# Gram stage of a fused embedding, attention and mixture kernel: the low half of the turned z split off later, the symmetric block turned, hand-overs cut into pieces

## The chip, the cores and the metric

The kernel runs on one core of a Trainium2 chip. The metric is the device time of one execution in microseconds (us); lower is better. Before the change the median of three runs is 1134.87 us (1134.55 to 1137.13).

Each core has TensorE (PE in the profile, its weight loads PEld), VectorE (DVE), ScalarE (ACT), GpSimd (POOL) and SyncE (SP), which issues most transfers. Each engine works through its own instructions in order, and they meet at semaphores.

## The reference, cut to what matters

```python
h = tok(x)                                          # 4 images of 64x64x64: a 3x3 filter with weights made per pixel
h = concatenate([h, txt(x_txt)], axis=1)            # 4 x (4096 + 32) tokens of 64 values
h = h + attn(layernorm(h))
h = h + moe(layernorm(h)); h = h + retention(layernorm(h)); h = h + moe1(layernorm(h))

def attn(m):                                        # N = 4 sequences, L = 4128, 8 heads of 32
    mn = layernorm(m) * gamma + beta
    q, k, v = mn @ Wq, mn @ Wk, mn @ Wv
    g = sigmoid(mn @ Wg + bg)
    att = softmax(einsum('slhc,tlhc->sth', q, k) * scale, axis=1)     # over the 4 sequences
    return (einsum('sth,tlhc->slhc', att, v) * g) @ Wo + bo
```

The attention runs between the four sequences: its 4x4 scores for each head sum over all 4128 positions. So the kernel needs only the Gram matrix G = sum over positions of z z^T, where z is the 256-vector of one position (4 sequences of 64 values), and it is symmetric. The weights of the score then give, for each head, a mixed value matrix.

## The kernel before, in words

`hid` holds h in SBUF, as 128 partitions x 4 sequences x 33 tiles x 64 values. The attention goes over 11 groups g of three tiles each (`NG`, `TG`).

**The end of the embedding** (the PE, DVE and ACT programs from L1582, L1659 and L1744). For each image b, DVE makes seven terms, PE adds each in PSUM with an identity product (L1622, four quarters of 512 columns per term), and ACT copies the finished image of 2048 columns to `hid` in one instruction (`store`, L1771). DVE waits for all four copies (L1735), then sends `embed_done` (L1737), for which POOL (L1405) and the loads of the attention's weights (L1503) wait, and goes on with `attn_v`.

**The Gram stage.** The order is written out by hand. On DVE, step g (L787) does `ln_norm` of g+1 (L387, writes z), `var` of g+2 (L373, L374), `ln_stats` of g+3 (L364 to L367, sum, mean and centring) and `low` of g (L781). ACT (L1197) squares the centred values (L413), brings the turned z from PSUM to `sig` with gamma and beta (L1201) and rounds it to `ztH` (L1203). POOL raises the variance to the power -1/2 (L417). PE (L245) turns z (L254) and adds the group to G (L261), as two blocks of 128 rows and all 257 columns, the last one a column of ones. `low` subtracts `ztH` from `sig` and writes `ztL`, the part that the rounding lost. The centred values, `sig` and z have two buffers each.

**The hand-over** (L808 to L857 on DVE, L267 to L287 on PE). DVE takes G from PSUM, brings in gamma and beta and sends `gram_out` (L823). PE multiplies it by the key weights in two halves of four products (L275) and sends `x_ready` once, DVE multiplies by the query weights (L830) and sums over the channels (L832), PE sums over the partitions (L285), DVE makes the softmax and, in two pieces i, the mixed weights: product, rounded high half, low half (L853, L856, L857), each piece with `wmix_ready`.

**The mix.** For 44 steps k (four for each group) PE computes a gate (L301) and a mix (L315) of step k, and projects step k-1 (L326); ACT makes the sigmoid (L1227) and evacuates (L1234); DVE multiplies the two (`weigh`, L865) and adds the attention to `hid` (`add`, L872). `mix` of k waits for `weigh` of k-2, and the projection of k-1 for `weigh` of k-1. Between them run the norms of the next stage (L429 to L437) with POOL's part (L442 to L457).

## Time and profile before

| | before |
|---|---|
| runs (median of 3) | 1134.87 us |
| profiled execution, its own time | 1134.38 us |
| its span, first to last instruction | 1132.5 us |
| busy: PE, DVE, ACT, POOL | 986.5, 742.4, 440.4, 251.6 us |
| mean granted TensorE clock | 0.965 of 2.4 GHz |
| last term of the embedding to first norm of the Gram stage | 149.4 to 158.1 us |
| Gram loop, first to last norm | 158.1 to 206.6 us |
| hand-over, to the first product of the mix | 211.3 to 230.4 us |

Times in the rows are counted from the start of the span. A row of the timeline gives start, duration, engine, line and operation; what stands in brackets is how long the engine sat idle before it and whose work ended that. Instructions of one engine overlap by some tens of ns, so the distance of two starts, not the duration, is what one of them costs in a row.

### The profile page before, as it was taken

To read this page: it belongs to the slowest core of one execution; us is meant where nothing else is said; L and a number is where in the kernel's file an instruction comes from. 1 tells how busy PE (TensorE), PEld (TensorE's weight loads), DVE (VectorE), ACT (ScalarE), POOL (GpSimd) and SP (SyncE) were. 2 spreads that over 40 slices of the span, in tenths; PEclk is the share of its full clock that TensorE was granted. 3 is DMA by queue.
4 is the path that set the end of the run, shared out by engine and by line. 5 is a ranking of instruction groups with operands and counts; after the bars stand their busy time and mean duration, and the time that the engine had idled before them with its cause. 6 is when DMAs were issued, how large, how long until landed. Compare 5 with 4: busy or idle time off the path is not lost. (4 is left out here: it accounts for less than half of the span.)

```text
span 1132.5 us, 18048 instructions
## 1 busy us (share of the span) xinstructions
PE 986.5 (87%) x7189; PEld 586.2 (52%) x7189; DVE 742.4 (66%) x1366; ACT 440.4 (39%) x641; POOL 251.6 (22%) x172
## 2 busy tenths in 40 slices
PE   2689967689999988999998699999769999999996
PEld 0234445467777654444444377777634444444442
DVE  1799959644443657676767488888756666666652
ACT  1010035323333344545454123232246565656653
POOL 1000024234543441000000143444221222111100
PEclk9699989889999999999999799999979999999999
DMA  8876030000000000000000000000055555585554
GB/s 184 196 168 136 0 88 1 0 4 1 1 1 2 1 28 1 1 1 1 1 1 1 0 29 29 29 29 15 1 120 131 125 126 126 128 183 122 128 115 104
DMA packets 42178, 66.69 MB, mean 59 GB/s; under 512 B 30800, under 2 KB 32816, under 8 KB 40304
## 3 DMA queue, kind: packets, MB, share of 16 engines
q1 hardware_dynamic: 41600, 64.89, 25.5%
q8 instruction: 58, 0.95, 0.4%
q10 hardware_dynamic: 432, 0.59, 0.2%
q14 instruction: 24, 0.20, 0.1%
q0 software_dynamic: 64, 0.07, 0.0%
HBM read 60.14 MB, written 5.36 MB: 58 GB/s over the span
## 5 line engine op out<-in xcount | busy, mean ns | idle before, releaser
L417 POOL TENSOR_TENSOR ln_rs<-ln_ve,nhalf 128x12 f32<-128x12 f32 x44 | 101.4, 2304 | 328.7 <-DVE ln_ve L374 227.9
L1343 ACT ACTIVATE hc<-ps 128x768 f32<-128x768 f32 x176 | 133.0, 808 | 78.2 <-PE ps L605 78.0
L605 PE MATMUL ps<-zc,gw1x 64*64 64x384 f32 x1408 | 132.9, 493 | 9.2 <-DVE zc L1061 9.2
L616 PE MATMUL ps<-hc,gw 64*64 64x384 f32 x1408 | 129.2, 482 | 0.0
L1061 DVE SCALAR_TENSOR_TENSOR zc<-ztm,cS 128x768 f32<-128x768 f32 x88 | 99.7, 1147 | 42.1 <-DMA cS<-router_weights 39.8
L1010 DVE TENSOR_TENSOR hc<-hact,ps 128x768 f32<-128x768 f32 x88 | 83.8, 953 | 55.3 <-PE ps L541 34.2
L1622 PE MATMUL ps<-ring,ident 128*128 128x512 f32 x224 | 99.1, 603 | 5.5 <-DVE ring L1718 2.5
L865 DVE TENSOR_TENSOR zs<-sig,ps 128x768 f32<-128x768 f32 x44 | 42.0, 954 | 93.6 <-PE ps L315 90.1
L1309 ACT ACTIVATE hact<-ps,fb 128x768 f32<-128x768 f32 x88 | 74.5, 898 | 53.4 <-PE ps L531 53.4
L616 PEld LDWEIGHTS ps<-hc,gw 64*64 64x64 f32 x1408 | 53.8, 133 | 59.7 <-issue 55.6
L605 PEld LDWEIGHTS ps<-zc,gw1x 64*64 64x64 f32 x1408 | 50.0, 133 | 60.8 <-issue 58.9
L442 POOL TENSOR_TENSOR lnbuf<-hid,ln_mean 128x768 f32<-128x768 f32 x21 | 31.6, 1506 | 200.0 <-DVE ln_mean L430 200.0
L1622 PEld LDWEIGHTS ps<-ring,ident 128*128 128x128 f32 x224 | 43.0, 194 | 61.0 <-issue 52.5
L1437 POOL TENSOR_TENSOR rot<-rA,rB 128x512 f32<-128x512 f32 x33 | 48.5, 1470 | 100.7 <-DVE rB L1114 100.7
L315 PE MATMUL ps<-ztH,wmH 128*128 128x384 f32 x176 | 64.7, 368 | 4.9 <-DVE wmL L857 4.9
L550 PE MATMUL ps<-hc,fw 128*64 128x384 f32 x352 | 67.6, 504 | 0.3 <-DVE hc L1010 0.3
L531 PE MATMUL ps<-ztm,fw 64*128 64x384 f32 x352 | 64.0, 483 | 0.7 <-DVEq L895 0.7
L1227 ACT ACTIVATE sig<-ps,bgc 128x768 f32<-128x768 f32 x44 | 39.8, 904 | 63.0 <-PE ps L301 60.8
L1718 DVE TENSOR_TENSOR ring<-rows,wdyn 128x2048 f32<-128x2048 f32 x28 | 62.6, 2285 | 1.2 <-PE ps L1622 1.1
L315 PE MATMUL ps<-ztL,wmH 128*128 128x384 f32 x176 | 60.0, 341 | 0.0
L315 PE MATMUL ps<-ztH,wmL 128*128 128x384 f32 x176 | 59.5, 338 | 0.0
L413 ACT ACTIVATE lnbuf<-lnbuf 128x768 f32<-128x768 f32 x44 | 37.0, 840 | 42.0 <-DVE lnbuf L367 27.1
(232 smaller groups left out, 1705.8 us busy)
## 6 DMA issues: line engine op xcount, KB each, us to landing
cS<-router_weights SPq DMA_DIRECT2D x88, 384.0 KB, 8.8
rows<-in_x_rows_dram SPq DMA_DIRECT2D x24, 528.0 KB, 11.3
tabc<-in_tables_dram SPq DMA_DIRECT2D x11, 384.0 KB, 3.0
out_dram<-hid SPq DMA_DIRECT2D x8, 384.0 KB, 10.8
xch<-in_x_dram SPq DMA_DIRECT2D x2, 1024.0 KB, 9.8
lnbuf<-in_x_dram SPq DMA_DIRECT2D x2, 1024.0 KB, 21.2
wdyn<-dynamic_weights SPq DMA_DIRECT2D x8, 144.0 KB, 3.2
out_dram<-hid SPq DMA_DIRECT2D x4, 256.0 KB, 3.7
```

Source lines behind the costliest of these rows:

```text
L315: mm = pe.matmul(ps[:, 2 + 2 * (k % 2) + h, 0:TW], w[:, 2 * i + h, pair, P * mc:P * mc + P], z[:, g, pair, :], start=(n == 0), stop=(n == 5))
L417: p.tensor_tensor(ln_rs[:, par], ln_ve[:, par], nhalf[:, :], ALU.pow).then_inc(S(ph + "rs_ready"), 1)
L531: mm = pe.matmul(ps[:, 2 * (u % 2) + h, 0:TW], fw1[half[h], P * e:P * e + P], ztm[half[h], par, c, :], start=True, stop=True)
L550: mm = pe.matmul(ps[half[h], 6, 0:TW], fw2[:, e, :], hc[:, u % 4, h, :], start=False, stop=(e == 3), skip_group_check=True)
L605: mm = pe.matmul(ps[half[f], 2 * (u % 2) + h, 0:TW], gw1x[half[h], P * e + 64 * f:P * e + 64 * f + 64], zc[half[h], k, :], start=True, sto ...
L616: mm = pe.matmul(ps[half[h], ZX + r, 0:TW], gw2[half[r], e, :], hc[half[r], u % 4, h, :], start=(e == 0), stop=(e == 7), skip_group_check= ...
L1010: v.tensor_tensor(hc[:, u % 4], hact[:, u % 4], ps[:, 4:6, 0:TW], ALU.mult).then_inc(S("mhc_ready"), 1)
L1061: v.scalar_tensor_tensor(zc[:, k:k + 2, :], ztm[:, par, q // 4, :].unsqueeze(1).to_broadcast([P, 2, TW]), 1.0, cS[:, q // 4, e:e + 2, :], ...
L1309: s.activation(hact[:, u % 4], ps[:, b:b + 2, 0:TW], ACT.Gelu, bias=fb1[:, e:e + 1]).then_inc(S("mh_act"), 1)
L1343: s.activation(hc[:, u % 4], ps[:, b:b + 2, 0:TW], ACT.Relu).then_inc(S("xh_act"), 1)
L1622: mm = pe.matmul(ps[:, base + q, :], ident[:, :], ring[:, k % RING, 8 * q:8 * q + 8, :], start=(n == 0), stop=(n == NTERM - 1))
L1718: return v.tensor_tensor(buf, rows[:, u, i, :, j:j + WW], wdyn[:, u, 3 * i + j, :].unsqueeze(1).to_broadcast([P, CP, WW]), ALU.mult)
```

## The change

- ACT writes the turned z of each group to a buffer of its own, `za[:, g]`, instead of `sig[:, par]`. `za` lies at the same addresses as `ztL`, so `low` works in place. `low` leaves the Gram loop: groups 0 and 1 are done between `gram_out` and the query product, groups 2 to 10 in the mix, one ahead of `weigh(k)` for each k divisible by 4. PE waits for `zt_split` before the gate of each group.
- Of G's second block only columns 128 to 256 are summed. The missing block is the transpose of a part of the first: DVE copies it (`upper`), PE turns it, DVE reads it back, so the block's three parts are three instructions instead of two.
- `x_ready` comes after each half of the key product; DVE's query product and channel sum are done half by half.
- The mixed weights come in four pieces instead of two, each for one half mc of the channels.
- The last image is copied in four quarters; DVE's statistics of groups 0 and 1 start at the first, and the order at the start of `attn_v` is statistics 0 and 1, variances 0 and 1, `embed_done`, norm 0, statistics 2.

```diff
+            upper = sb("upper", [P, P], F32, attn)
+            unsplit = ExitStack()
+            with unsplit:
+                za = sb("za", [P, NG, 2, TW], F32, unsplit)
             ztL = sb("ztL", [P, NG, 2, TW], F32R, attn)
...
-                        mm = pe.matmul(ps[:, m, 0:B * D + 1], z[0:rows_, t, P * m:P * m + P], z[0:rows_, t, :],
+                        mm = pe.matmul(ps[:, m, P * m:B * D + 1], z[0:rows_, t, P * m:P * m + P], z[0:rows_, t, P * m:B * D + 1],
...
+            pe.wait_ge(S("upper_out"), 1)
+            pe.transpose(ps[:, 3, 0:P], upper[:, :], ident[:, :]).then_inc(S("lower_mm"), 1)
...
-            mm.then_inc(S("x_ready"), 1)
+                mm.then_inc(S("x_ready"), 1)
...
+                if k % 4 == 0:
+                    pe.wait_ge(S("zt_split"), g + 1)
...
-                if k in (0, 2):
-                    pe.wait_ge(S("wmix_ready"), k // 2 + 1)
+                if k < 4:
+                    pe.wait_ge(S("wmix_ready"), k + 1)
...
-                low(g, par)
+            image(0)
             ln_stats(v, "a", 0, 0)
+            image(1)
+            ln_stats(v, "a", 1, 1)
             var(0, 0)
-            ln_stats(v, "a", 1, 1)
+            var(1, 1)
+            v.wait_ge(S("embed_out"), B + 3)
+            v.wait_ge(S("txt_put"), 16 * B)
+            v.sem_inc(S("embed_done"), 1)
             ln_norm(v, "a", 0, 0)
-            var(1, 1)
             ln_stats(v, "a", 2, 0)
...
+            v.tensor_copy(upper[:, :], ps[:, 0, P:2 * P]).then_inc(S("upper_out"), 1)
...
+            v.scalar_tensor_tensor(gS[:, 0], ps[:, 0, 0:B * D].rearrange("p (b d) -> p b d", b=B), gcol, gamma(B), ALU.mult, ALU.mult)
+            v.scalar_tensor_tensor(gS[:, 1, 2:4], ps[:, 1, P:2 * P].rearrange("p (b d) -> p b d", b=2), gcol, gamma(2), ALU.mult, ALU.mult)
+            v.wait_ge(S("lower_mm"), 1)
+            link(v.scalar_tensor_tensor(gS[:, 1, 0:2], ps[:, 3, 0:P].rearrange("p (b d) -> p b d", b=2), gcol, gamma(2), ALU.mult, ALU.mult))
...
+            low(0)
+            low(1)
...
             for h in range(2):
+                v.wait_ge(S("x_ready"), h + 1)
...
+                ins = v.tensor_reduce(part[:, 32 * h:32 * h + 32], prodX[:, 4 * h:4 * h + 4, :].rearrange("p m (h c) -> p (m h) c", c=HC), X, ALU.add)
+            ins.then_inc(S("part_ready"), 1)
...
             for i in range(2):
+                for mc in range(2):
+                    hd = slice(HEADS // 2 * mc, HEADS // 2 * mc + HEADS // 2)
+                    cols = slice(P * mc, P * mc + P)
...
             for k in range(NK):
+                if k % 4 == 0 and k // 4 + 2 < NG:
+                    low(k // 4 + 2)
                 weigh(k)
...
-                if late(g, 2):
-                    s.wait_ge(S("zt_split"), g - 1)
-                s.activation(sig[:, par], ps[:, 2 + 2 * par:4 + 2 * par, 0:TW], ACT.Identity, bias=aff[:, 1:2], scale=aff[:, 0:1]).then_inc(S("za_ready"), 1)
+                s.activation(za[:, g], ps[:, 2 + 2 * par:4 + 2 * par, 0:TW], ACT.Identity, bias=aff[:, 1:2], scale=aff[:, 0:1]).then_inc(S("za_ready"), 1)
...
+            def store_quarters(b):
+                for q in range(4):
+                    s.wait_ge(S("quarter_summed"), q + 1)
+                    s.activation(hid[:, b, 8 * q:8 * q + 8, :], ps[:, 4 * (b % 2) + q, :].rearrange("p (c w) -> p c w", w=WW), ACT.Copy).then_inc(S("embed_out"), 1)
```

## Rows read from the trace of the kernel before

**Rows 1.** Timeline of DVE, one turn of the Gram loop (start, duration, what).

```profile
172.41 0.95 DVE L387 TENSOR_TENSOR zs<-lnbuf,ln_rs 128x768 f32<-128x768 f32 x1
...
174.26 0.17 DVE L374 TENSOR_SCALAR ln_ve<-ln_var 128x12 f32<-128x12 f32 x1
...
175.53 0.96 DVE L367 TENSOR_TENSOR lnbuf<-hid,ln_mean 128x768 f32<-128x768 f32 x1
176.40 0.95 DVE L781 TENSOR_TENSOR ztL<-sig,ztH 128x768 fp32r<-128x768 f32 x1
```

**Rows 2.** Timeline of DVE, norms of groups 0, 1, 9 and 10.

```profile
158.13 0.96 DVE L387 TENSOR_TENSOR zs<-lnbuf,ln_rs 128x768 f32<-128x768 f32 x1 [0.42 <-POOL ln_rs L417]
...
162.68 0.96 DVE L387 TENSOR_TENSOR zs<-lnbuf,ln_rs 128x768 f32<-128x768 f32 x1
...
201.58 0.95 DVE L387 TENSOR_TENSOR zs<-lnbuf,ln_rs 128x768 f32<-128x768 f32 x1
...
203.51 0.95 DVE L781 TENSOR_TENSOR ztL<-sig,ztH 128x768 fp32r<-128x768 f32 x1
206.62 0.96 DVE L387 TENSOR_TENSOR zs<-lnbuf,ln_rs 128x768 f32<-128x768 f32 x1 [2.16 <-POOL ln_rs L417]
```

**Rows 3.** Timeline of POOL, the powers of groups 0 and 10.

```profile
155.80 2.29 POOL L417 TENSOR_TENSOR ln_rs<-ln_ve,nhalf 128x12 f32<-128x12 f32 x1 [4.26 <-DVE ln_ve L374]
...
203.68 2.91 POOL L417 TENSOR_TENSOR ln_rs<-ln_ve,nhalf 128x12 f32<-128x12 f32 x1 [2.59 <-DVE ln_ve L374]
```

**Rows 4.** Source view of line 417 (min/median/max duration in ns).

```profile
L417 POOL TENSOR_TENSOR ln_rs<-ln_ve,nhalf x44: 2268/2273/2910, 155.8 to 1066.0; 128x12 f32<-128x12 f32 x44
```

**Rows 5.** Timeline of all engines, the other long power.

```profile
623.77 0.95 DVE L387 TENSOR_TENSOR lnbuf<-lnbuf,ln_rs 128x768 f32<-128x768 f32 x1
623.94 2.91 POOL L417 TENSOR_TENSOR ln_rs<-ln_ve,nhalf 128x12 f32<-128x12 f32 x1 [5.05 <-DVE ln_ve L374]
```

**Rows 6.** Timeline of all engines, end of the embedding.

```profile
149.38 1.88 ACT L1771 ACTIVATE hid<-ps 128x2048 f32<-128x2048 f32 x1 [22.16 <-PE ps L1622]
151.41 0.14 POOL L1407 MEMSET zs<- 128x3 f32 x2 [114.66 <-DVEq L1737]
151.43 0.95 DVE L364 TENSOR_REDUCE ln_sum<-hid 128x12 f32<-128x768 f32 x1 [11.87 <-ACT hid L1771]
```

**Rows 7.** Page, part 5: the embedding's sums on PE (busy, mean ns).

```profile
L1622 PE MATMUL ps<-ring,ident 128*128 128x512 f32 x224 | 99.1, 603 | 5.5 <-DVE ring L1718 2.5
```

**Rows 8.** Timeline of PE: Gram sums, key product, first mix, first projection.

```profile
178.99 2.77 PE L261 MATMUL ps<-zs 128*128 128x257 f32 x12
...
215.29 3.00 PE L275 MATMUL ps<-wk,gramS 64*128 64x256 f32 x16 [2.39 <-DVE gramS L823]
...
230.36 0.69 PE L315 MATMUL ps<-ztH,wmH 128*128 128x384 f32 x1 [4.89 <-DVE wmL L857]
...
236.95 0.87 PE L326 MATMUL ps<-zs,wo 128*64 128x384 f32 x4
```

**Rows 9.** Timeline of DVE: query product, channel sum, first mixed weights.

```profile
218.43 2.48 DVE L830 TENSOR_TENSOR prodX<-ps,wq 128x1024 f32<-128x1024 f32 x2 [3.20 <-PE ps L275]
220.94 2.29 DVE L832 TENSOR_REDUCE part<-prodX 128x64 f32<-128x2048 f32 x1
...
227.09 1.23 DVE L853 TENSOR_TENSOR prodX<-wv,attS 128x1024 f32<-128x1024 f32 x1
```

**Rows 10.** Timeline of DVE in the mix, ahead of the weigh of step 8.

```profile
262.20 0.56 DVE L872 TENSOR_TENSOR hid<-hid,ps 128x384 f32<-128x384 f32 x1 [0.26 <-PE ps L341]
265.27 0.95 DVE L865 TENSOR_TENSOR zs<-sig,ps 128x768 f32<-128x768 f32 x1 [2.52 <-PE ps L315]
```

**Rows 11.** Timeline of POOL in the same stretch.

```profile
267.38 2.29 POOL L417 TENSOR_TENSOR ln_rs<-ln_ve,nhalf 128x12 f32<-128x12 f32 x1 [6.63 <-DVE ln_ve L437]
```

**Rows 12.** Windows: busy us of PE, PEld, DVE, ACT, POOL; granted clock; DMA.

```profile
177.30:182.10 4.80, 3.48 (x18) 2.80 (x18) 4.70 (x8) 2.51 (x4) 2.27 (x1) 1.00 0.00 0
...
230.30:233.10 2.80, 2.74 (x9) 2.75 (x10) 2.73 (x4) 0.00 (x0) 0.00 (x0) 0.50 0.02 6
```

More of the change, by code:

```diff
@@ L777, in attn_v, with low, image @@
         def attn_v(v, once):
-            def low(g, par):
+            def low(g):
                 v.wait_ge(S("z1h_ready"), g + 1)
-                v.tensor_tensor(ztL[:, g], sig[:, par], ztH[:, g].bitcast(F32), ALU.subtract).then_inc(S("zt_split"), 1)
+                v.tensor_tensor(ztL[:, g], za[:, g], ztH[:, g].bitcast(F32), ALU.subtract).then_inc(S("zt_split"), 1)
+            def image(g):
+                v.wait_ge(S("embed_out"), B - 1 + min(4, (TG * g + TG - 1) // 8 + 1))
             def var(g, par):
@@ L815, in attn_v @@
             gS = gramS[:, :, :].rearrange("p m (b d) -> p m b d", b=B)
-            for m in range(2):
-                ins = v.scalar_tensor_tensor(gS[:, m], ps[:, m, 0:B * D].rearrange("p (b d) -> p b d", b=B), gcol, gam[:, :].unsqueeze(1).to_broadcast([P, B, D]), ALU.mult, ALU.mult)
-            link(ins)
+            gamma = lambda n: gam[:, :].unsqueeze(1).to_broadcast([P, n, D])
+            v.scalar_tensor_tensor(gS[:, 0], ps[:, 0, 0:B * D].rearrange("p (b d) -> p b d", b=B), gcol, gamma(B), ALU.mult, ALU.mult)
+            v.scalar_tensor_tensor(gS[:, 1, 2:4], ps[:, 1, P:2 * P].rearrange("p (b d) -> p b d", b=2), gcol, gamma(2), ALU.mult, ALU.mult)
+            v.wait_ge(S("lower_mm"), 1)
+            link(v.scalar_tensor_tensor(gS[:, 1, 0:2], ps[:, 3, 0:P].rearrange("p (b d) -> p b d", b=2), gcol, gamma(2), ALU.mult, ALU.mult))
             for m in range(2):
@@ L823, in attn_v @@
             v.tensor_tensor(gramS[:, :, :], gramS[:, :, :], ps[:, 2, 0:256].unsqueeze(1).to_broadcast([P, 2, 256]), ALU.add).then_inc(S("gram_out"), 1)
-            v.wait_ge(S("attw_in"), 16 * 10)
-            v.wait_ge(S("x_ready"), 1)
+            low(0)
+            low(1)
             v.wait_ge(S("attw_in"), 16 * 10)
             link = once
-            v.wait_ge(S("x_ready"), 1)
             for h in range(2):
+                v.wait_ge(S("x_ready"), h + 1)
                 link(v.tensor_tensor(prodX[:, 4 * h:4 * h + 4, :].rearrange("p (s r) c -> p r s c", r=2), ps[:, 4 + 2 * h:6 + 2 * h, :].rearrange("p r (s c) -> p r s c", s=2),
                                      wq2[:, :].unsqueeze(1).unsqueeze(1).to_broadcast([P, 2, 2, 256]), ALU.mult))
-            v.tensor_reduce(part[:, :], prodX[:, :, :].rearrange("p m (h c) -> p (m h) c", c=HC), X, ALU.add).then_inc(S("part_ready"), 1)
+                ins = v.tensor_reduce(part[:, 32 * h:32 * h + 32], prodX[:, 4 * h:4 * h + 4, :].rearrange("p m (h c) -> p (m h) c", c=HC), X, ALU.add)
+            ins.then_inc(S("part_ready"), 1)
             v.wait_ge(S("att_ready"), 1)
@@ L1198, in high @@
                 s.wait_ge(S("z1_turned"), g + 1)
-                if late(g, 2):
-                    s.wait_ge(S("zt_split"), g - 1)
-                s.activation(sig[:, par], ps[:, 2 + 2 * par:4 + 2 * par, 0:TW], ACT.Identity, bias=aff[:, 1:2], scale=aff[:, 0:1]).then_inc(S("za_ready"), 1)
+                s.activation(za[:, g], ps[:, 2 + 2 * par:4 + 2 * par, 0:TW], ACT.Identity, bias=aff[:, 1:2], scale=aff[:, 0:1]).then_inc(S("za_ready"), 1)
                 s.wait_ge(S("za_ready"), g + 1)
-                s.activation(ztH[:, g], sig[:, par], ACT.Copy).then_inc(S("z1h_ready"), 1)
+                s.activation(ztH[:, g], za[:, g], ACT.Copy).then_inc(S("z1h_ready"), 1)
             def step(g, par, ahead, far):
@@ L1622, in add_terms @@
                         mm = pe.matmul(ps[:, base + q, :], ident[:, :], ring[:, k % RING, 8 * q:8 * q + 8, :], start=(n == 0), stop=(n == NTERM - 1))
-                    mm.then_inc(S("term_used"), 1)
+                        if b == B - 1 and n == NTERM - 1:
+                            mm.then_inc(S("quarter_summed"), 1)
+                    if b < B - 1 or n < NTERM - 1:
+                        mm.then_inc(S("term_used"), 1)
             conv(0)
@@ L1734, in _ @@
                     term.then_inc(S("term_ready"), 1)
-            v.wait_ge(S("embed_out"), B)
-            v.wait_ge(S("txt_put"), 16 * B)
-            v.sem_inc(S("embed_done"), 1)
             attn_v(v, once)
@@ L1779, in _ @@
             conv(1)
-            for b in range(1, B):
+            for b in range(1, B - 1):
                 store(b)
+            store_quarters(B - 1)
             attn_s(s)
```

15 lines of the change are left out of this document (7 added, 8 removed).

## The prediction, made before the changed kernel was run

> **What bounds the kernel now.** I read the page first, for the shares. PE is the busiest engine, but the change touches only a stretch of some 85 us in which PE is not always the limit, so what counts is who ends the waits there. I then read the timelines of DVE, POOL, ACT and PE over that stretch, and last the windows with the granted clock.
>
> In the Gram loop DVE works without a gap. From the norm of group 1 to that of group 9 there are eight turns in 38.90 us [rows 2], so 4.86 us each, and the window of one turn shows DVE 4.70 of 4.80 us busy and PE 3.48 [rows 12]. DVE is the bound. Behind it stands a second chain that is nearly as long: norm, variance, POOL's power, next norm. In a turn the small variance step begins 1.85 us after the norm and takes 0.17 [rows 1]. POOL starts 0.08 us later, which agrees with group 10, where the power starts 2.10 us after the norm of group 9 [rows 2, 3]. The power takes 2.27 us (median of 44) [rows 4], and a norm that waits for it starts 0.04 us after its end: 155.80 + 2.29 against 158.13 [rows 2, 3]. That chain is 2.10 + 2.27 + 0.04 = 4.41 us a turn, only 0.45 under DVE's own 4.86. After the loop, each engine waits for the other in turn up to the first product of the mix, and from there PE is without gaps.
>
> **1. `low` leaves the loop.** DVE's turn loses one start-to-start distance, 0.87 us (as from 175.53 to 176.40) [rows 1], and would be 3.99. The power's chain takes over at 4.41. So a turn gains 0.45, not 0.87, and eight turns gain 3.6 us. What is late next is the norm, waiting about 0.4 us for POOL in each turn. ACT's square is ready: centring ends 4.08 us after the norm [rows 1], the square some 0.9 later, and the variance that reads it would begin at 4.41 + 0.87 = 5.28; ACT is busy 2.51 us a turn [rows 12].
>
> The last turn (norm 9 to norm 10) is 5.04 us now, since the power there takes 2.91 instead of 2.27 us [rows 2, 3]. It began 0.17 us after a `low`. The only other power of 2.91 us began 0.17 us after another DVE tensor_tensor with two SBUF inputs [rows 5]; all the rest began beside a reduce or a PSUM operation or an idle DVE. With `low` gone nothing runs on DVE when this power begins, so I take 4.41: a gain of 0.6 (bounds 0 and 0.64). The Trainium skill (SBUF — State Buffer, "SBUF: two separate sides") says that VectorE and GpSimd share a port pair as an exclusive lock, which a VectorE operation with two SBUF inputs takes and for whose end the other waits. The two long powers agree with that half. The other half, that a VectorE operation which comes second waits for the whole GpSimd instruction, does not show: centring starts at 175.53, within the power that began near 174.5, and runs 0.96 us, no longer than DVE's other operations of this size [rows 1].
>
> **2. The start.** The last term is summed in four quarters of two matmuls, 99.1 us / 224 = 0.44 us each [rows 7], so a quarter every 0.88, and the last one ends at 149.38 [rows 6]. The first is ready at about 146.75. ACT copies 2048 columns in 1.88 us [rows 6]; a quarter lies between a proportional 0.47 and a full 1.88, and I take 0.6, near the first since most of such an instruction's time goes by columns. DVE wakes 0.17 us after a copy's end (151.26 to 151.43) [rows 6], at 147.55. Two statistics of 2.1 us each end at 151.8. ACT has stored the last quarter at 150.0 and squares group 0 at once and group 1 from 151.8 to 152.65, so the two variances end at 153.9. Here the change adds a wait: `embed_done` is behind them, so POOL's memset and first power, and SP's weight loads behind the same semaphore, start near 154.0 instead of 151.4. The loads have 50 us of slack before PE needs them, so they cost nothing. Power 0 runs from about 154.1 to 156.4, norm 0 at 156.45 instead of 158.13. From norm 0 to norm 1 it is 4.55 us now [rows 2], and `var(1)`, 1.06 (1.85 + 0.08 - 0.87 of the norm) [rows 1], has moved ahead, so 3.49: norm 1 at 159.95 instead of 162.68. Power 1 (156.5 to 158.8, or 159.4 if norm 0 lengthens it) is in time. Gain 2.7 us. Bounds: 1.7 if POOL's part decides also at norm 1, 3.9 if all moved with the first quarter.
>
> **3. The narrow block.** Twelve matmul instructions of 257 columns take 2.77 us [rows 8], 0.23 each. Six of them shrink to 129 columns: 0.12 each if time goes by columns, 0.23 if weight loads bound them. The turning of z, six instructions of 128 columns with weight loads of the same size, takes 3.48 - 2.77 = 0.71 us [rows 8, 12], 0.12 each, so I take 0.12: 0.67 us less in each group, hidden in all but the last, where it lies on the path. Gain 0.67 (bounds 0 and 0.7). Against it DVE gets a 128x128 copy and one more instruction for the block, by 128-column neighbours 0.2 and 0.15 us. PE's turn of the copy is over before DVE has done the blocks that need no turning. Cost 0.35 (bounds 0.2 and 0.8, the latter if DVE waits for PE).
>
> **4. The key product.** Now `gram_out` is at 215.25, the product ends at 218.29, DVE begins at 218.43 and ends at 223.23 [rows 8, 9]. After it, lows 0 and 1 fill 1.8 us of a wait of 3.20 us that stands there now [rows 9], so they are free, and end as the first half arrives (215.29 + 1.55). DVE begins near 216.97, and the two products and two half sums take 2 x 1.26 + 1.14 + 1.22 = 4.9 us against 4.8 now. End at 221.85: gain 1.4 us (bounds 0.9 and 1.6).
>
> **5. The mixed weights.** One piece of three operations takes from 227.09 to the start of the mix at 230.36 [rows 8, 9], 3.2 us. Operations of 1024 and 768 elements take 1.23 and 0.95 us [rows 9, 10], so 512 take 0.67, and a half piece (0.71 + 0.46 + 0.60) about 1.8. The mix starts 1.95 after the softmax instead of 3.27. But four pieces take 7.25 us instead of 6.3, and behind them stands low 2 (0.87) before the first weigh, which so starts at 8.1 and ends at 9.05. PE has its two mixes done at 8.55 and must wait for it: projection 0 at 9.1, against 236.95 - 227.09 = 9.86 now [rows 8]. Gain 0.75 (bounds 0 and 1.3). Of the clock: the mix starts at 1.2 GHz (0.50 in 230.3 to 233.1) [rows 12], and I leave its length as it is.
>
> **6. The lows in the mix.** Nine of 0.87 us. Ahead of the weigh of step 8 DVE sits idle for 2.52 us and PE ends the wait [rows 10]; the low goes in there, and the add of the earlier step is ahead of it. Cost 0; if that cover were gone, 9 x 0.87 = 7.8 us. POOL is idle at that point too (6.63 us before 267.38) [rows 11], so nothing meets there.
>
> **Sum.** 3.6 + 0.6 + 2.7 + 0.67 - 0.35 + 1.4 + 0.75 = 9.4 us. The profiled execution took 1134.38 us (span 1132.5, and 1.9 around it), so the changed one would take 1125.0; the median of the runs is 0.5 above it, so about 1125.5. All behind the mix's start moves forward as a block, since PE bounds the mix.
>
> **The rivals.**
> (a) *The power takes 2.9 us in every turn*, now that norms wait on it. Then the chain is 5.05 a turn, nine turns lose 5.8 of the gain, and the time is 1131.3. For it: two of 44 took 2.91. Against: power 0, whose norm also waited with DVE idle, took 2.29 [rows 3]. Chance 0.04.
> (b) *The lows in the mix are not hidden.* Should POOL be in an instruction of up to 2.3 us when a low comes, and the low wait for it, it would end 2.3 + 0.9 = 3.2 us after the add, 0.7 past the idle 2.52, so some 6 us over nine; in full series they cost 7.8. Time 1131.5 to 1133.3. Against: POOL's idle stretch [rows 11]. The lock of the page on SBUF named above would make this, were POOL busy there. Chance 0.04.
> (c) *The start gives little*, because `embed_done` sits behind both variances and ACT squares late: 1.5 to 2.7 less, or PE's narrow products cost as much as wide ones, 0.67 less. Time 1127 to 1129. Chance 0.13.
> (d) *Slower: the clock.* PE is less busy in the loop (2.8 of 4.4 us instead of 3.48 of 4.86), and the mix now starts with a stop before projection 0. PE ran at the half clock from 230.3 to 233.1 after idling [rows 12]. If the stop-and-go holds 1.2 GHz well into the mix, each step costs about 3 us more (two steps took 6.6 us from 230.36 to 236.95, 2.8 of them at the half clock [rows 8, 12], so 5.2 at the full one, and a projection comes on top); from the fourth such step on the change loses, five would give 1140.5. In the loop alone the half clock would make PE's 2.8 us into 5.6 a turn, over the 4.41, and eat the 9 to 10 us, no more. Against: the loop keeps 1.00 with 1.4 us idle in each turn [rows 12]. The Trainium skill (TensorE: Matmul & The Clock Gate, "What's actually happening") says that the clock is halved by default and released by activity, and so speaks against thinning PE's work; at the idle share of this loop the trace shows no fall. Chance 0.02 in the mix, 0.02 in the loop alone (about 1135).
>
> **The numbers.** The forecast gets 0.75. The likeliest time is 1125.5. Its own bounds sum to about -3 and +2.5, as few of them come together; (c) reaches to 1129. The range 1122.0 to 1129.3 leaves out (a), (b) and (d), 0.12, and a little of the tails. About 0.3% (3.4 us) is what a measurement of this kernel tells from no change: faster by more is the forecast, (c) and half of (a) and (b), 0.92; the rest of these and the loop's clock are the same, 0.06; slower 0.02.
>
> **What would show it.** Right: norms 4.41 us apart, each idle 0.4 before it with POOL's power as its releaser; power 10 at 2.27; norm 1 near 160.0 and norm 10 near 199.7; DVE's query product about 1.7 us after `gram_out`; a wait of PE of about 0.5 us before projection 0; no longer wait of PE in the mix. Wrong: powers of 2.9; norms over 4.6 apart; PE waiting for DVE before a projection of step 4, 8 and on; a clock of 0.50 in the loop; the stages after the mix longer than before by more than 1 us.

## The result, and the profile after

The changed kernel takes 1124.26 us (median of 4 runs, 1123.45 to 1124.79) against 1135.70 us for the kernel before (4 runs, 1134.55 to 1137.13): ratio 0.9895, 95% interval 0.9883 to 0.9907. The forecast was 1125.5 (1122.0 to 1129.3). The profiled execution took 1124.79 us, where the sum of the parts gave 1125.0. Its span fell from 1132.5 to 1123.0 us.

The interval lies below 1, so the change is a gain of about 1%. All of it lies between the embedding and the first projection of the mix. The embedding's last sum ends at 149.38 us before [rows 6] and at 150.19 us after, through an earlier part of the kernel that the change doesn't touch; in the other runs below it ends anywhere from 149.32 to 150.79. So I count from there, not from the start of the span. The stages, in us:

| | before | forecast | after |
|---|---|---|---|
| embedding's last sum to norm 0 | 8.75 | 7.07 | 6.77 |
| norm 0 to norm 1 | 4.55 | 3.49 | 3.38 |
| norm 1 to norm 10 | 43.94 | 39.69 | 39.69 |
| norm 10 to key product | 8.67 | 8.35 | 8.04 |
| key product to channel sum (the small matmuls behind `part`) | 7.99 | 6.6 | 7.11 |
| channel sum to mixed weights | 3.81 | 3.81 | 3.38 |
| mixed weights to projection 0 | 9.86 | 9.1 | 9.04 |
| sum | 87.57 | 78.1 | 77.41 |
| projection 0 to the end | 895.55 | 895.55 | 895.40 |

The sum is 10.16 us shorter; the later start takes 0.81 back.

The start, from the timeline of all engines after (start, duration, engine, line, operation, then the idle time before it and its releaser):

```profile
147.61 0.60 ACT L1794 ACTIVATE hid<-ps 128x512 f32<-128x512 f32 x1 [19.58 <-PE ps L1644]
148.24 0.95 DVE L372 TENSOR_REDUCE ln_sum<-hid 128x12 f32<-128x768 f32 x1 [7.87 <-ACT hid L1794]
...
150.19 0.60 ACT L1794 ACTIVATE hid<-ps 128x512 f32<-128x512 f32 x1 [0.26 <-PE ps L1644]
...
154.42 0.17 DVE L382 TENSOR_SCALAR ln_ve<-ln_var 128x12 f32<-128x12 f32 x1
154.54 0.14 POOL L1429 MEMSET zs<- 128x3 f32 x2 [116.99 <-DVEq L815]
154.64 4.53 POOL L425 TENSOR_TENSOR ln_rs<-ln_ve,nhalf 128x12 f32<-128x12 f32 x2
156.96 0.96 DVE L395 TENSOR_TENSOR zs<-lnbuf,ln_rs 128x768 f32<-128x768 f32 x1 [2.37 <-POOL ln_rs L425]
```

A quarter is copied in the estimated 0.60 us. DVE starts 1.95 us ahead of the last quarter, does all four steps of two groups without a gap, and then everything hangs on POOL, which was let go only at 154.54. Its second power begins 0.06 us ahead of norm 0, and neither is longer for it (2.27 and 0.96 us).

The loop, in DVE's timeline, and the source view of POOL's power:

```profile
164.75 0.96 DVE L395 TENSOR_TENSOR zs<-lnbuf,ln_rs 128x768 f32<-128x768 f32 x1 [0.33 <-POOL ln_rs L425]
169.16 0.96 DVE L395 TENSOR_TENSOR zs<-lnbuf,ln_rs 128x768 f32<-128x768 f32 x1 [0.32 <-POOL ln_rs L425]
```

```profile
L425 POOL TENSOR_TENSOR ln_rs<-ln_ve,nhalf x44: 2267/2271/2905, 154.6 to 1056.6; 128x12 f32<-128x12 f32 x44
```

Norms are 4.41 us apart where they were 4.86 [rows 2], and the wait before each is on POOL. That is the second chain of the forecast. The power takes its 2.27 us.

The hand-over, in the timeline of PE:

```profile
175.30 2.14 PE L265 MATMUL ps<-zs 128*128 128x257 f32 x12
...
208.07 3.78 PE L281 MATMUL ps<-wk,gramS 64*128 64x256 f32 x16 [2.11 <-DVE gramS L842]
...
215.18 0.64 PE L291 MATMUL ps<-part,ones 64*128 64x32 f32 x8 [0.57 <-DVE part L851]
...
220.50 0.69 PE L323 MATMUL ps<-ztH,wmH 128*128 128x384 f32 x1 [3.98 <-DVE wmL L880]
...
227.60 0.87 PE L334 MATMUL ps<-zs,wo 128*64 128x384 f32 x4 [0.23 <-DVE zs L888]
```

and in the windows (length, then busy us of PE, PEld, DVE, ACT, POOL; granted clock; DMA):

```profile
204.00:206.00 2.00, 1.08 (x4) 0.44 (x3) 1.81 (x7) 0.13 (x1) 0.72 (x1) 1.00 0.00 0
206.00:208.00 2.00, 0.00 (x0) 0.00 (x0) 1.93 (x6) 0.00 (x0) 0.00 (x0) 0.67 0.00 0
208.00:210.00 2.00, 1.93 (x10) 1.58 (x12) 1.75 (x3) 0.00 (x0) 0.00 (x0) 0.50 0.00 0
```

The windows of the kernel before, around the start of its key product at 215.29:

```profile
215.00:216.00 1.00, 0.71 (x6) 0.67 (x8) 0.23 (x1) 0.00 (x0) 0.00 (x0) 1.00 0.00 0
216.00:217.00 1.00, 1.00 (x8) 0.82 (x8) 0.00 (x0) 0.00 (x0) 0.00 (x0) 0.56 0.00 0
```

The group's products shrank from 2.77 [rows 8] to 2.14 us. The key product became longer, 3.78 us against 3.00 [rows 8]: it now runs wholly at 1.2 GHz, and the clock fell in 206 to 208 us, where PE did nothing. The last idle stretch ahead of it is 2.11 us; in the kernel before it was 2.39 [rows 8], and there the clock fell only at 216.1 us, 0.8 us into the product. The small matmuls behind it are the other way round: 0.64 us at full clock, where they took 1.06 at half clock before.

### The profile page after: what moved, and what is told of

Read it like the earlier page. It is cut to its first block and busy times, and to the rows that moved or that the text cites. A ratio compares the mean times of both kernels' runs of the same rounds, so it can differ in the third digit from the quotient of the medians.

```text
span 1123.0 us, 18062 instructions
## 1 busy us (share of the span) xinstructions
PE 979.7 (87%) x7190; PEld 582.8 (52%) x7190; DVE 743.3 (66%) x1375; ACT 440.1 (39%) x644; POOL 251.3 (22%) x172
```

## The experiments

Each edit is against the changed kernel. One table holds all stages (same columns as above; "tail" is projection 0 to the end), ahead of the verdicts one by one. The kernel before ran beside each group: 1135.69 us beside e1 to e4, 1137.66 beside f1 to f4, 1135.97 beside g1 to g3, 1136.87 beside g4.

| | median us | ratio, 95% | to norm 0 | norm 0-1 | norm 1-10 | to key | to sum | to weights | to proj. 0 | tail |
|---|---|---|---|---|---|---|---|---|---|---|
| after | 1124.26 | 0.9895, 0.9883-0.9907 | 6.77 | 3.38 | 39.69 | 8.04 | 7.11 | 3.38 | 9.04 | 895.40 |
| e1 | 1130.05 | 0.9945, 0.9925-0.9965 | 6.77 | 3.38 | 43.94 | 9.56 | 7.11 | 3.37 | 8.62 | 895.61 |
| e2 | 1130.97 | 0.9950, 0.9934-0.9965 | 6.77 | 3.38 | 44.79 | 9.53 | 7.11 | 3.38 | 8.58 | 895.53 |
| e3 | 1126.07 | 0.9913, 0.9889-0.9936 | 6.77 | 3.38 | 39.68 | 8.20 | 7.11 | 3.37 | 9.03 | 895.45 |
| e4 | 1129.08 | 0.9944, 0.9924-0.9964 | 10.63 | 3.38 | 39.69 | 8.05 | 7.10 | 3.38 | 9.04 | 895.56 |
| f1 | 1124.41 | 0.9883, 0.9860-0.9906 | 5.81 | 3.39 | 39.69 | 8.05 | 7.11 | 3.38 | 9.09 | 895.89 |
| f2 | 1124.28 | 0.9881, 0.9855-0.9906 | 6.78 | 5.44 | 35.80 | 8.04 | 6.52 | 3.37 | 9.97 | 897.66 |
| f3 | 1128.07 | 0.9922, 0.9893-0.9951 | 6.78 | 3.38 | 39.69 | 8.05 | 8.82 | 3.81 | 9.12 | 895.80 |
| f4 | 1130.69 | 0.9938, 0.9916-0.9961 | 6.78 | 3.38 | 39.69 | 8.05 | 7.11 | 3.38 | 10.99 | 899.45 |
| g1 | 1124.62 | 0.9895, 0.9875-0.9914 | 6.78 | 3.38 | 39.69 | 8.05 | 6.50 | 3.39 | 9.69 | 896.97 |
| g2 | 1124.96 | 0.9896, 0.9876-0.9917 | 6.77 | 3.38 | 39.68 | 8.04 | 6.51 | 3.38 | 9.04 | 897.76 |
| g3 | 1123.42 | 0.9893, 0.9862-0.9924 | 5.81 | 3.38 | 39.69 | 7.89 | 7.11 | 3.39 | 8.81 | 895.55 |
| g4 | 1123.25 | 0.9876, 0.9859-0.9893 | 5.82 | 3.39 | 39.70 | 7.90 | 7.04 | 3.39 | 8.17 | 895.41 |

Up to the mixed weights, stages that an edit doesn't touch repeat to 0.02 us, so a difference of 0.1 us can be read there. The stage to projection 0 moves by up to 0.08 us with the clock (f1, f3), and the tail, in which no edit lies, takes 895.4 to 895.9 us in most runs but up to 899.45 in f4. The totals carry about 2 us of uncertainty.

**e1: the lows back in the loop.**

```diff
@@ step of the Gram loop, behind ln_stats
+                low(g)
@@ attn_v, behind gram_out
-            low(0)
-            low(1)
@@ the mix
-                if k % 4 == 0 and k // 4 + 2 < NG:
-                    low(k // 4 + 2)
```

> The changed kernel with all eleven lows back at the end of their loop steps, nothing else undone. Theory (the power's chain of 4.41 us bounds the changed loop, DVE's own 4.86 the old one): norms 4.86 us apart from norm 1 to norm 9, the last turn 5.04 with a power of 2.91 us, norms without a wait for POOL; 8 x 0.45 + 0.63 = 4.2 us lost in the loop, and some 0.2 us won back where low 2 stood ahead of the first weigh: about 1128.3 against the changed kernel's 1124.3. Rival (low was worth its whole 0.87 us in each turn): 9 us lost, 1133. Rival (the loop is bound by PE or ACT): no loss, 1124.

Norms 1 to 10 take 43.94 us again, to the hundredth what they took before: 4.25 us is what moving `low` gives in the loop. The last power, in POOL's timeline, is long again:

```profile
196.12 2.27 POOL L425 TENSOR_TENSOR ln_rs<-ln_ve,nhalf 128x12 f32<-128x12 f32 x1 [2.59 <-DVE ln_ve L382]
200.99 2.91 POOL L425 TENSOR_TENSOR ln_rs<-ln_ve,nhalf 128x12 f32<-128x12 f32 x1 [2.60 <-DVE ln_ve L382]
```

The run lost 5.8 us in all, more than that. PE's timeline shows from where:

```profile
176.31 2.13 PE L265 MATMUL ps<-zs 128*128 128x257 f32 x12
180.45 0.92 PE L258 MATMUL ps<-ident,zs 128*128 128x128 f32 x6 [2.01 <-DVE zs L395]
181.16 3.81 PE L265 MATMUL ps<-zs 128*128 128x257 f32 x12
...
204.94 1.49 PE L258 MATMUL ps<-ident,zs 128*128 128x128 f32 x6 [2.20 <-DVE zs L395]
```

The narrow products with the old 4.86 us turn leave PE idle for 2.01 us in a turn at full clock, and from 171 to 195 us its clock falls in every second turn. In the loop that is hidden, but the last group runs at half clock and the key product comes 1.52 us late (9.56 against 8.04). The kernel before had 1.38 us idle a turn and the changed one has 1.56, and the clock falls in neither. Rival (d)'s mechanism is real, then, though this change does not set it off.

**e2: the low right behind the variance**, so that it is under way when the power begins.

```diff
@@ step, behind var
+                if g >= 1:
+                    low(g - 1)
@@ the same removals as in e1, and low(NG - 1) behind the loop
```

> As the kernel with the lows in the loop, but each low stands right behind the variance, so that it begins just before POOL's power does, as at 203.51 in the trace of before; the low of a group comes one step later there. DVE has the same work. Theory (a tensor_tensor with two SBUF inputs that is under way on DVE keeps POOL's power from starting): every power takes 2.9 us instead of 2.27, the chain norm, variance, power, norm becomes 2.10 + 2.91 + 0.04 = 5.05 us, longer than DVE's 4.86, so norms are 5.05 apart and the time is about 1.7 us above the kernel with the lows at the end of the step. Rival (the 2.91 us of two powers is something else, a fetch or chance): powers stay at 2.27, norms 4.86 apart, the same time as that kernel.

The timelines of DVE and POOL, one turn:

```profile
176.32 0.95 DVE L789 TENSOR_TENSOR ztL<-za,ztH 128x768 fp32r<-128x768 f32 x1
```

```profile
176.50 2.91 POOL L425 TENSOR_TENSOR ln_rs<-ln_ve,nhalf 128x12 f32<-128x12 f32 x1 [2.14 <-DVE ln_ve L382]
181.54 2.91 POOL L425 TENSOR_TENSOR ln_rs<-ln_ve,nhalf 128x12 f32<-128x12 f32 x1 [2.14 <-DVE ln_ve L382]
```

All eight powers from that of group 3 on take 2.91 us instead of 2.27, and norms are 5.05 us apart, the figure of rival (a). Norms 1 to 10 take 0.85 us more than in e1, not the 1.7 expected: the first turn, whose power meets a reduce, takes 4.41 us, and the last takes 5.04 in e1 as well. So what makes a power long is the DVE operation with two SBUF inputs that it meets at its start, and nothing of its own. With the lows gone from there, rival (a) has no cause.

**e3: the block wide again**, without the copy and the turn.

```diff
-   mm = pe.matmul(ps[:, m, P * m:B * D + 1], ..., z[0:rows_, t, P * m:B * D + 1],
+   mm = pe.matmul(ps[:, m, 0:B * D + 1], ..., z[0:rows_, t, :],
-   pe.wait_ge(S("upper_out"), 1)
-   pe.transpose(ps[:, 3, 0:P], upper[:, :], ident[:, :]).then_inc(S("lower_mm"), 1)
```

> The changed kernel with both blocks of the Gram matrix summed over all 257 columns, without the copy, its turn and the third part. Theory (the narrow block pays only behind the last norm, 0.6 us, and costs DVE 0.35): Gram sums of 2.77 us in each group and 2.96 in the last, 0.6 us later there, 0.35 won behind it, norms still 4.41 us apart: 0.3 us slower in this stretch, about 1124.5. A second effect to look for: PE is busier in the loop and has no turn between, so its clock may fall later or earlier than at 207 us, where it fell in the changed kernel; if it stays at 2.4 GHz into the key product, that product takes 3.0 us or less instead of 3.78 and the two effects cancel. Rival (PE's work bounds the turn): norms further apart than 4.41, some us slower.

The products take 2.96 us in the last group, and norm 10 to key product 8.20 us against 8.04. The narrow block is worth 0.16 us net in the trace, half of the forecast's 0.67 - 0.35 (g3 shows where the other half is). The totals (1126.07 and 1124.26, their intervals overlapping) can't tell 0.16 us from none. The key product runs at half clock here too, though PE is idle for only 0.93 us a turn; so the thinner loop isn't the cause of that.

**e4: the last image stored and read whole**, in the new order of the start.

```diff
-   v.wait_ge(S("embed_out"), B - 1 + min(4, (TG * g + TG - 1) // 8 + 1))
+   v.wait_ge(S("embed_out"), B)
-   for b in range(1, B - 1):
-       store(b)
-   store_quarters(B - 1)
+   for b in range(1, B):
+       store(b)
@@ PE's increments and the wait ahead of embed_done go back to whole images
```

> The changed kernel with the last image copied in one instruction of 1.88 us, the new order of the statistics and variances kept. Theory (the start is worth some 2 us at norm 0, and the new order without the quarters is worth nothing or less, since embed_done stands behind both variances): statistics begin 2.05 us after PE's end, variances end 6.35 after it, norm 0 at about 10.9 us after PE's end, against 6.8 in the changed kernel and 8.75 before; norm 1 follows at 3.4. So 3 to 4 us slower than the changed kernel, about 1128. Rival (the order alone gave the gain): norm 0 at 8 us or less after PE's end, 1 us slower.

Norm 0 comes 10.63 us behind the last sum instead of 6.77, so the quarters are worth 3.86 us. The new order alone costs 1.88 us there (10.63 against 8.75) and gives 1.17 back at norm 1. The cost is POOL, released at 158.28 us in this run:

```profile
157.17 0.95 DVE L381 TENSOR_REDUCE ln_var<-lnbuf 128x12 f32<-128x768 f32 x1
158.15 0.17 DVE L382 TENSOR_SCALAR ln_ve<-ln_var 128x12 f32<-128x12 f32 x1
158.28 0.14 POOL L1429 MEMSET zs<- 128x3 f32 x2 [120.85 <-DVEq L815]
```

**f1: `embed_done` ahead of the two variances**, the wait that this order added.

```diff
+   v.wait_ge(S("embed_out"), B + 3)
+   v.wait_ge(S("txt_put"), 16 * B)
+   v.sem_inc(S("embed_done"), 1)
    var(0, 0)
    var(1, 1)
-   (the same three lines)
```

> The changed kernel with embed_done sent as soon as the last quarter is stored and the statistics of groups 0 and 1 are issued, ahead of the two variances instead of behind them. Theory (the new place of embed_done costs the start about 1 us, since POOL's first power begins 0.1 us after it, at 154.64, though the variance of group 0 is ready at 153.53): first power 1.0 us earlier, norms 0 and 1 each 1.0 to 1.1 earlier after PE's last sum, all behind moved forward by that: about 1 us faster than the changed kernel. Rival (the second variance or the second power sets norm 1): norm 0 earlier, norm 1 where it was, same time.

POOL's first power now begins behind the first variance alone:

```profile
152.23 0.14 POOL L1429 MEMSET zs<- 128x3 f32 x2 [114.09 <-DVEq L813]
...
154.28 4.53 POOL L425 TENSOR_TENSOR ln_rs<-ln_ve,nhalf 128x12 f32<-128x12 f32 x2 [1.92 <-DVE ln_ve L382]
156.60 0.96 DVE L395 TENSOR_TENSOR zs<-lnbuf,ln_rs 128x768 f32<-128x768 f32 x1 [1.41 <-POOL ln_rs L425]
```

Norm 0 comes at 5.81 instead of 6.77 us: 0.96 won for three moved lines, and g3 and g4 show the same 5.81 and 5.82. The total of this run doesn't show it: its embedding ended 0.60 us later, and the tail took 0.49 more.

**f2: a loop in another order**, so that the variance comes later in the turn and its power has slack: norm g+1, centring g+3, sum g+4, variance g+3.

```diff
-   if far is not None:
-       var(far, par)
-   if g + 3 < NG:
-       ln_stats(v, "a", g + 3, 1 - par)
+   if g + 3 < NG:
+       next(parts[g + 3], None)
+   if g + 4 < NG:
+       parts[g + 4] = ln_stats_parts(v, "a", g + 4, par)
+       next(parts[g + 4])
+   if g + 3 < NG:
+       var(g + 3, 1 - par)
@@ ahead of the loop: the sum of group 3 and the variance of group 2
```

> The changed kernel with another order on DVE in the loop: norm of g+1, centring of g+3, sum of g+4, variance of g+3, so that a whole turn lies between a variance and its norm. Work and instructions are the same. Theory (in the changed loop POOL's power bounds the turn at 4.41 us, and DVE's own work would allow 3.99): norms 3.99 us apart without a wait for POOL; the way to norm 1 is 2.1 us longer, as a sum and a variance stand ahead of it, the last turn is 2.4; norm 10 about 3.3 us earlier, the kernel 3 us faster than the changed one. Rival (ACT's square is late for the variance, or PE's sums bound): norms still 4.3 or more apart, no gain or a loss.

DVE is the bound again, and no norm of the loop waits for POOL until the last; the nine powers from that of group 2 on start beside a norm, are all long, and it doesn't matter before the last:

```profile
169.72 0.96 DVE L395 TENSOR_TENSOR zs<-lnbuf,ln_rs 128x768 f32<-128x768 f32 x1
...
173.82 0.96 DVE L395 TENSOR_TENSOR zs<-lnbuf,ln_rs 128x768 f32<-128x768 f32 x1
```

```profile
169.90 2.91 POOL L425 TENSOR_TENSOR ln_rs<-ln_ve,nhalf 128x12 f32<-128x12 f32 x1 [1.18 <-DVE ln_ve L382]
```

Turns take 4.10 us instead of 4.41. The expected 3.99 is missed by 0.1, about what the variance waits for ACT's square, which was part of the rival; the last turn takes 3.12 instead of 2.4. The work that fills the pipeline costs 2.06 us at norm 1, so 1.83 is left at norm 10, not the 3.3 expected. The key product began at full clock (2.94 us), 0.59 more won. Then 0.93 is lost in the first mixes, which ran at half clock longer, and 2.26 in the tail. The total is the same as without it.

**f3: the key product handed over whole.**

```diff
-                mm.then_inc(S("x_ready"), 1)
+            mm.then_inc(S("x_ready"), 2)
```

> The changed kernel with x_ready sent only after both halves of the key product (DVE's halves stay). Theory (the handing over in halves lets DVE begin 1.7 us earlier, at 210.26 where the product ends at 211.85): DVE's first query product begins 0.1 us after the product's end, the sum over the channels ends 1.7 us later, about 1.7 us slower. Rival (the lows or the halves of DVE's work take the time, not the wait): 0.3 us or less.

DVE's first query product begins when the product is done, at half clock 3.90 us behind its start (2.19 with two pieces):

```profile
208.15 3.78 PE L281 MATMUL ps<-wk,gramS 64*128 64x256 f32 x16 [2.11 <-DVE gramS L842]
...
212.05 1.23 DVE L849 TENSOR_TENSOR prodX<-ps,wq 128x1024 f32<-128x1024 f32 x1 [2.22 <-PE ps L281]
```

Handing over in two is worth 1.71 us here, and 0.43 more because the small matmuls come while the clock is up (0.64 instead of 1.07 us); projection 0 is 2.24 us later in all.

**f4: the mixed weights in two pieces**, as before.

```diff
-   for mc in range(2):
-       (three operations on half of the columns), wmix_ready + 1
+   (three operations on all columns), wmix_ready + 2
```

> The changed kernel with the mixed weights made in two pieces of 1024 elements as before. Theory (four pieces start the mix 1.3 us earlier, and DVE's later end gives 0.5 of it back): mix starts 3.3 us after the softmax instead of 1.95, DVE is done with the weights 0.8 us earlier and PE doesn't wait ahead of its first projection, which comes 9.9 us after the softmax instead of 9.04: 0.8 us slower. Rival (the clock comes back at the same moment whatever the start, so an earlier start buys only products at the half clock): 0.5 us or less.

Projection 0 comes 1.95 us later, where 0.8 was expected. In the windows the clock is at half until 227.5 us:

```profile
223.00:225.00 2.00, 2.00 (x7) 2.00 (x7) 1.86 (x3) 0.00 (x0) 0.00 (x0) 0.50 0.03 8
225.00:227.00 2.00, 2.00 (x9) 1.56 (x10) 1.69 (x3) 0.00 (x0) 1.43 (x14) 0.50 0.00 0
```

The mix starts at 222.3, so it has 5.2 us of half clock; the kernel before, with the same two pieces, had 2.8 (230.36 to 233.2) and took 9.86. By my estimate the 2.4 us between them cost 1.2, and the pieces themselves the other 0.8. The tail is 4.05 us longer, with no edit in it. The part that I can place is the start of the first moe stage, where in each run PE waits 2.2 us for ACT. PE's timeline behind that wait:

```profile
411.80 0.89 PE L476 MATMUL ps<-ident,mz 128*128 128x128 f32 x3 [2.23 <-ACT ztm L1281]
...
413.11 2.52 PE L539 MATMUL ps<-ztm,fw 64*128 64x384 f32 x8
```

The same eight products take 1.45 us in the changed kernel, behind the same wait of 2.24 us:

```profile
409.48 0.55 PE L476 MATMUL ps<-ident,mz 128*128 128x128 f32 x3 [2.24 <-ACT ztm L1284]
...
410.23 1.45 PE L539 MATMUL ps<-ztm,fw 64*128 64x384 f32 x8
```

From the first gelu to the last it is 208.6 us in f4 and f2, 208.2 in g1 and 210.4 in g2, against 206.6 to 206.7 in the kernel before, the changed kernel and all other runs. In each of the four the windows at 404 to 420 us show a fall of the clock; in g2 it is at 0.50 from 412 to 420. So the same wait sometimes costs 1.5 to 3.7 us in this stage (g2 has 2.4 of its 3.7 left at the end); what decides it is left open. Of the rest of f4's longer tail, 0.8 us lies just behind this stage, at 614 to 623 us of the changed kernel's time, and 0.7 behind 824 us; their causes are left open.

**g1: PE kept at work ahead of the key product**, by eight products that nothing reads.

```diff
+            for _ in range(8):
+                pe.matmul(ps[:, 7, 0:P], ident[:, :], ident[:, :], start=True, stop=True, ...)
             pe.wait_ge(S("gram_out"), 1)
```

> After the change, with eight small products (128x128, nothing reads them) on TensorE between the cross product and the key product, where it otherwise waits 2.11 us for the finished Gram. The clock theory: the key product took 3.78 us here instead of 3.00 because the granted clock stood at 0.50 from 207 us on, and it stood there because TensorE was idle before; kept busy, it stays at 1.00, the key product takes some 2.9 us, the first query product begins 0.5 us earlier (2.19 to about 1.7 us behind the start of the key product), the partition sum 0.5 to 0.9 us earlier, projection 0 as much: total 0.5 to 1.0 us below the kernel after. The rival (the longer key product comes from the two hand-overs, or the clock falls by itself after the loop): key product 3.8 us as before, no gain, and the eight products may hold the key product up by a few tenths.

```profile
205.97 1.95 PE L277 MATMUL ps<-ident 128*128 128x128 f32 x16
208.25 2.00 PE L283 MATMUL ps<-wk,gramS 64*128 64x256 f32 x16 [0.33 <-DVE gramS L844]
210.17 1.98 PE L288 MATMUL ps<-gw,ones 128*128 128x512 f32 x4
214.75 0.64 PE L293 MATMUL ps<-part,ones 64*128 64x32 f32 x8 [2.60 <-DVE part L853]
```

The key product takes 2.00 us instead of 3.78, so the clock was the whole of its added length. The channel sum comes only 0.61 us earlier, since DVE, with its two lows until 209.9, is now the later one. But PE, done sooner, is now idle for 2.60 us behind it, the clock falls at 215 us instead of 220, and the first mixes lose 0.65 of it. The gap was only moved.

**g2: the same, and fourteen more ahead of the mix.**

```diff
+                if k == 0:
+                    for _ in range(14):
+                        pe.matmul(ps[:, 7, 0:P], ident[:, :], ident[:, :], start=True, stop=True, ...)
                 if k < 4:
                     pe.wait_ge(S("wmix_ready"), k + 1)
```

> The same eight products, and fourteen more between the first gate products and the first mix, where TensorE waits 3.98 us for the mixed weights. The clock theory: the first mixes run at 1.00 (0.34 us a product) instead of 0.50 to 0.62 (0.52 us for ten of them); mixed weights to projection 0 takes 9.04 us minus at most 10 times 0.18, so about 7.5 to 8.5 us (VectorE's pieces may bound it before that); total 1 to 2 us below the kernel after. The rival (VectorE's weighing with the low halves bounds this stage): 8.8 to 9.04 us, and no more gain than with the eight products alone.

The mixes run at full clock, and PE waits for DVE instead, so this stage takes its 9.04 us either way: the rival was right. DVE's own chain is four pieces of 1.79 us, a low of 0.87 and a weighing of 0.95, which makes 8.98:

```profile
226.84 0.87 PE L339 MATMUL ps<-zs,wo 128*64 128x384 f32 x4 [1.09 <-DVE zs L893]
```

**g3: three waits moved.** f1; POOL's low half of the gate weights behind the finished Gram; low 2 behind the first weighing.

```diff
             p.wait_ge(S("wgh_ready"), 1)
+            p.wait_ge(S("gram_out"), 1)
@@ the mix
+                weigh(k)
                 if k % 4 == 0 and k // 4 + 2 < NG:
                     low(k // 4 + 2)
-                weigh(k)
```

> After the change, with three small things moved: the embedding is reported done before the first two variances (0.95 us earlier at the first norm, as one run has already shown), POOL waits for the finished Gram before it makes the low half of the gate weights, and the low half of turn 2 comes behind the first weighing of the mix. Port theory: VectorE's two tensor_scalars of the diagonal took 0.63 us beside POOL's 0.72 us; without it 0.48 us, so upper copy to Gram finished 0.15 us shorter (3.90 to 3.75 us); the first low halves of VectorE (two inputs, 0.91 us each) may now lie beside it, and are not stretched. The late low half takes away TensorE's wait of 0.23 us at projection 0. In all 1.2 to 1.4 us up to projection 0. Rival: the times do not move, since the products are only lengthened by being a pair; then 0.95 us up to projection 0.

DVE's pair of tensor_scalars takes 0.48 us as before the change, not 0.63, and the stage to the key product 7.89 us instead of 8.04. PE's wait before projection 0 is gone (8.81 against 9.04), and up to there the run is 1.33 us shorter, within the 1.2 to 1.4 expected. But POOL's instruction now meets the two lows, and both sides stretch:

```profile
203.29 0.48 DVE L829 TENSOR_SCALAR tdiag<-ident,tsum 128x128 f32<-128x128 f32 x2
...
206.51 2.35 DVE L789 TENSOR_TENSOR ztL<-za,ztH 128x768 fp32r<-128x768 f32 x2
```

```profile
206.73 1.30 POOL L1436 TENSOR_TENSOR wgL<-wg,wgH 128x256 fp32r<-128x256 f32 x1 [8.01 <-DVE gramS L842]
```

1.82 became 2.35 us, 0.72 became 1.30, against the expectation that the lows would not be stretched. Each seems to wait for the other in turn: POOL's instruction ends at 208.03, 0.57 behind the first low (206.51 + 0.95), and the second low at 208.86, 0.83 behind POOL's. Here DVE was waiting for the key product anyway.

**g4: all of it together**, with eight more filling products behind the gate column sums.

```diff
+            for _ in range(8):
+                pe.matmul(ps[:, 3, 256:384], ident[:, :], ident[:, :], start=True, stop=True, ...)
             pe.wait_ge(S("part_ready"), 1)
```

> All that has shown a gain, together: the three small moves of g3 and the products that nothing reads, of g2, with eight more behind the gate column sums, where TensorE was idle for 2.60 us and the clock fell to 0.50 at 215 us. From the first norm to projection 0 the kernel after took 70.64 us. The clock theory says that the gains add up: 0.15 us for the two tensor_scalars, 0.6 us for the key product at full clock, and in the mix about 1 us: TensorE is no longer late (7.95 us of it at full clock in g2), and VectorE's own chain, four pieces of 1.79 us and one weighing of 0.95 us without the low half ahead of it, makes 8.1 us from the mixed weights to projection 0. Sum: 70.64 - 0.15 - 0.6 - 0.95 = 68.95 us, and with the 0.95 us at the start some 2.65 us earlier at projection 0, total about 1121.7 us. The rival (every TensorE gap that is closed opens another one that costs as much at half clock, as in g1, where 0.6 us was gained and 0.66 us lost): 70.3 us as in g3, total 1123.4 us. Which of the two, the clock in 218 to 226 us shows: 1.00, or 0.50 again.

The clock stays at 1.00 in every window from 204 to 228 us. Norm 0 to projection 0 takes 69.59 us against 70.64, where I expected 68.95: the 0.53 us by which the lows are stretched now counts, since the key product is quick (query product 2.14 us behind its start, 1.60 in g1). Both theories were part right. To projection 0 it is 2.00 us less than the changed kernel, the span is 1120.7 against 1123.0, and the median 1123.25. The ratio to the kernel before, 0.9876 (0.9859 to 0.9893), overlaps with the changed kernel's. It is the best that I have, by its trace; the timed runs don't separate the two. Left untried is g4 with POOL's instruction back in its old place.

## Why the prediction was right, point by point

1. **The loop: 3.6 forecast, 3.62 measured** (norm 1 to norm 9 in 35.28 us), **the last turn 0.6 and 0.63.** The step that carried this was to cost the chain behind the bound, 4.41 us, before taking DVE's whole 0.87 us. e1 takes back exactly 4.25 us, and e2 makes the rival (a) out of the same parts. My reading that all other powers before began beside a reduce, a PSUM operation or an idle DVE has one exception, at 427.06 us, beside a DVE operation of 0.25 us on `lg` alone; it took 2.28 us and changes nothing.
2. **The start: 2.7 forecast, 3.15 measured.** The copies took the 0.60 us written, and the wake-ups and POOL's late release came as written, each a little shorter. Rival (c) is out with that. The wait that the change adds here was seen, but its price was not told apart: f1 shows 0.96 us.
3. **The narrow block: 0.32 net forecast, 0.63 measured for the stage.** The block itself was sized right: from e3 to g3 the stage shrinks from 8.20 to 7.89 us, 0.31. The rest is a stall that I had overlooked in the trace before, where a tensor_scalar of two elements took 0.69 us beside POOL's instruction:

```profile
211.93 0.73 POOL L1413 TENSOR_TENSOR wgL<-wg,wgH 128x256 fp32r<-128x256 f32 x1 [5.34 <-ACT wgH L1216]
211.99 0.69 DVE L814 TENSOR_SCALAR tsum<-tsum 128x2 f32<-128x2 f32 x1
```

   The change takes away ACT's wait for the last low, ACT makes the high half earlier, and POOL's instruction comes 4.17 us behind norm 10 instead of 5.31. After, in the timelines of POOL and DVE:

```profile
204.20 0.72 POOL L1435 TENSOR_TENSOR wgL<-wg,wgH 128x256 fp32r<-128x256 f32 x1 [4.21 <-ACT wgH L1238]
```

```profile
204.57 0.63 DVE L829 TENSOR_SCALAR tdiag<-ident,tsum 128x128 f32<-128x128 f32 x2
205.13 0.22 DVE L831 TENSOR_SCALAR tsum<-tsum 128x2 f32<-128x2 f32 x1
```

   0.47 us is saved on the one and 0.15 paid on the pair ahead of it: 0.31 + 0.47 - 0.15 = 0.63. The step that failed is my sentence that the other half of the port's rule "does not show", which I had read from one kind of POOL instruction, the power, and put at nothing for the others. The Trainium skill (SBUF — State Buffer, "SBUF: two separate sides") lets a VectorE operation that comes second and needs the shared port pair wait for GpSimd's whole instruction. These rows agree with it: the operation of 0.69 us ends at 212.68, POOL's at 212.66. The centring within a power (0.96 us) does not.
4. **The key product: 1.4 forecast, 0.88 measured.** The mis-sized term is its first half, "215.29 + 1.55": that is half of a product that had full clock for its first 0.8 us. Now the clock is down from the start, DVE begins at 2.19 instead of 1.7 us behind it (a sign of being right that did not come), and g1, with the clock kept up, at 1.60. f3 prices the two pieces at 1.71 us under the new clock.
5. **Channel sum to mixed weights: 0 forecast, 0.43 measured**, the same clock with the other sign: it recovers before the small matmuls. Points 4 and 5 leave 1.31 of the 1.4.
6. **The mixed weights: 0.75 forecast, 0.82 measured.** PE waits for low 2 and the weighing before projection 0, by 0.23 us instead of 0.5. f4 gives 1.95 us for the four pieces, but 1.2 of that is its longer stretch of half clock; the forecast's own base was 9.86.
7. **The lows in the mix cost nothing:** the tail takes 895.40 us against 895.55, with eight more DVE operations in it (the ninth, low 2, stands ahead of projection 0). Rival (b) is out.
8. **The clock** (rival d) was priced too carelessly: I had set the narrow products against a row of the kernel before alone. The loop kept 1.00 with PE idle for 1.56 us of 4.41; in e1, idle for 2.01 of 4.86, the clock fell. The Trainium skill (TensorE: Matmul & The Clock Gate, "What's actually happening") ties the clock to activity; g1 and g4 agree with it, by a key product of 2.00 us instead of 3.78.

That the total came within 1.3 us of the forecast is in part luck: the start, the loop, the block, the small matmuls and the mix gave 0.45 + 0.05 + 0.31 + 0.43 + 0.07 more than written and the key product 0.52 less, 0.79 us together, and the embedding's later end took 0.81 away again. Of the 1.24 us between forecast and median, 1.03 is that the median lies 0.53 below the profiled execution, where I had put it 0.5 above.

## What to carry to other kernels

Before you take an operation out of a loop, add up the chain that comes second; the gain ends there, and here it was 0.45 of 0.87 us. Read which operation another engine's instruction meets at its start, and ask after any move whom it will meet instead: a power was 0.64 us longer, a two-element operation 0.47, for nothing but their neighbour. Compare stage by stage from an event that the change can't touch: here the stages ahead of the mix repeated to 0.02 us, while the untouched tail moved by up to 4 us and the totals with it; and when PE is made quicker or is left waiting, look at the clock of the next stage before you book the gain.
